# Three heads instead of two weighed on ScalarE, ahead of the bend

**Profiler page.** One profiled execution on the slowest core, in us unless ns is written; L12 is line 12 of the kernel. 1 busy time (PEld: TensorE's weight loads), 2 busy tenths in 40 slices (PEclk: granted clock), 3 DMA queues, 4 the chain that ended last, 5 costly groups with the idle time before them and its releaser, 6 DMA issues. The chain is left out here.

```text
span 1981.1 us, 36827 instructions
## 1 busy us (share of the span) xinstructions
PE 1408.6 (71%) x8139; PEld 954.0 (48%) x8139; DVE 1420.9 (72%) x3631; ACT 758.1 (38%) x2340; POOL 1109.8 (56%) x1237
## 2 busy tenths in 40 slices
PE   1755537767776776777737679888888888888830
PEld 0645436433333333333424456666666666666620
DVE  4778877855555555555835656888888888888888
ACT  0422226711111111111535634555555555555543
POOL 3255400067777777777145055767667676767243
PEclk9555555878777778777767789999999999999975
DMA  5567600277777777777343254666666666656321
GB/s 113 175 188 192 176 4 10 83 221 218 222 218 224 225 219 217 225 220 209 97 95 83 69 142 115 178 172 179 165 174 173 175 176 178 173 165 179 101 88 57
DMA packets 329527, 311.72 MB, mean 157 GB/s; under 512 B 172658, under 2 KB 266887, under 8 KB 328478
## 3 DMA queue, kind: packets, MB, share of 16 engines
q1 hardware_dynamic: 268221, 168.93, 29.9%
q0 software_dynamic: 45328, 123.85, 22.9%
q10 hardware_dynamic: 15808, 17.04, 2.6%
HBM read 230.84 MB, written 78.75 MB: 156 GB/s over the span
## 5 line engine op out<-in xcount | busy, mean ns | idle before, releaser
L1862 POOL DMA_INDIRECT arena<-l_table,src_idx x440 | 490.5, 1115 | 286.9 <-issue 121.3
L1199 POOL DMA_INDIRECT arena<-gcn_table,src_idx x440 | 421.2, 957 | 295.1 <-POOLq L1064 157.4
L1304 PE MATMUL banks<-arena,onehot 128*128 128x272 f32 x880 | 367.1, 547 | 159.1 <-DVE onehot L1315 63.0
L1350 DVE TENSOR_TENSOR acc<-acc,banks 128x272 f32 x440 | 192.7, 438 | 228.2 <-PE banks L1304 222.0
L1304 PEld LDWEIGHTS banks<-arena,onehot 128*128 128x128 f32 x880 | 193.4, 251 | 304.5 <-DVE onehot L1315 110.1
L2034 ACT ACTIVATE x<-banks 128x512 f32<-128x512 f32 (+1 forms) x233 | 138.9, 596 | 330.7 <-PE banks L1941 288.9
L1258 ACT ACTIVATE place_ring<-banks,ones 128x512 bf16<-128x512 f32 x110 | 75.6, 687 | 429.6 <-PE banks L1290 426.3
L1935 PE MATMUL banks<-xr_parts,place_ring 128*128 x1320 | 220.2, 278 | 25.5 <-issue 15.6
L2081 ACT ACTIVATE x<-arena,wbuf 128x64 f32<-128x64 f32 x880 | 222.2, 342 | 3.0 <-PE banks L2004 1.5
L2230 DVE TENSOR_TENSOR acc<-acc,banks 128x264 f32 x440 | 185.6, 422 | 49.7 <-PE banks L2004 31.4
L1941 PE MATMUL banks<-arena,ident 128*128 128x260 f32 x660 | 202.4, 389 | 0.0
(11 more groups left out here) (375 smaller groups left out, 2402.5 us busy)
## 6 DMA issues: line engine op xcount, KB each, us to landing
onehots_d<-onehot SPq DMA_DIRECT2D x110, 256.0 KB, 2.6
onehot<-onehots_d SPq DMA_DIRECT2D x56, 256.0 KB, 3.1
acc<-src_rows_d SPq DMA_DIRECT2D x110, 128.0 KB, 3.6
acc<-dst_rows_d SPq DMA_DIRECT2D x110, 128.0 KB, 4.2
places_d<-place_ring SPq DMA_DIRECT2D x110, 128.0 KB
place_ring<-places_d SPq DMA_DIRECT2D x110, 128.0 KB
place_ring<-attr_parts_d SPq DMA_DIRECT2D x440, 32.0 KB
x<-onehots_d SPq DMA_DIRECT2D x54, 256.0 KB
```

The lines of the kernel that those rows point to most:

```text
L1199: pool.indirect_dma_start(g_ring[:, t % RING, 0:FEAT], None, gcn_table, bass.IndirectOffsetOnAxis(ap=src_idx[:, t:t + 1], axis=0)).then_in ...
L1304: pe.matmul(bank[u % ACC_BANKS][:, 0:GCN_COLS], onehot[:, u, :], g_ring[:, u, :], start=True, stop=True).then_inc(summed1, 1)
L1350: dve.tensor_tensor(into, into, bank[t % ACC_BANKS][:, 0:GCN_COLS], ALU.add).then_inc(added1, 1)
L1862: pool.indirect_dma_start(slots[:, t % SLOTS, :], None, l3_table, bass.IndirectOffsetOnAxis(ap=src_idx[:, t:t + 1], axis=0)).then_inc(rows ...
```

**Timings so far.**

| | before |
|---|---|
| median of 3 runs | 1984.99 us (1981.01 to 1985.19) |
| profiled execution, time / span | 1983.63 / 1981.1 us |
| VectorE busy over the span | 1420.9 us (72%) |
| TensorE matmul busy | 1408.6 us (71%) |
| GpSimd busy | 1109.8 us (56%) |
| ScalarE busy | 758.1 us (38%) |

**Reference program.**

```python
x_l = (x @ W_l.T + b_l).reshape(n, HEADS, DIMS)
x_r = (x @ W_r.T + b_r).reshape(n, HEADS, DIMS)
s = x_l[src] + x_r[dst] + e_feat
s = leaky_relu(s, 0.2)
alpha = einsum('ehc,hc->eh', s, att)
ex = exp(alpha - segment_max(alpha, dst)[dst])
alpha = ex / (segment_sum(ex, dst)[dst] + 1e-16)
out = segment_sum(alpha[..., None] * x_l[src], dst)
```

**Change tried.** VectorE multiplies one head of a quad's rows instead of two, ScalarE three instead of two. ScalarE's multiplies move from the end of the even step to its beginning, ahead of the bend; the copy of the shares, which raises `beside3`, becomes a part of its own behind the bend and the own rows, and alone waits for `deposited3`.

```diff
-DVE_HEADS = 2
+DVE_HEADS = 1
...
                 def beside(q):
                     g, k = divmod(q, GQ)
                     act.wait_ge(exped3, g + 1)
-                    act.wait_ge(deposited3, g + 1)
                     if q == 0:
...
                             act.activation(weighted[:, t % 8, d], slots[:, t % SLOTS, d], ACT.Identity,
                                            scale=shares3[:, g % 2, 4 * k + j, hd:hd + 1])
+
+                def shares_beside(q):
+                    g, k = divmod(q, GQ)
+                    act.wait_ge(deposited3, g + 1)
                     act.copy(weighted[:, q % 2 * 4:q % 2 * 4 + 4, FEAT:OUT_COLS], shares3[:, g % 2, 4 * k:4 * k + 4, :]).then_inc(beside3, 1)
 
                 for s in range(LAST_STEP + 1):
+                    for q in quads_at(s, 18):
+                        beside(q)
                     if s < PAIR_STEPS:
                         bend(s)
                     for o in own_at(s, 1):
                         own_copy(o)
                     for o in own_at(s, 3):
                         own_bend(o)
+                    for q in quads_at(s, 18):
+                        shares_beside(q)
                     for g in groups_at(s, 17):
                         weights(g)
-                    for q in quads_at(s, 18):
-                        beside(q)
```

**Effect.** The kernel now needs 2.8% less time.

| | before | after |
|---|---|---|
| median | 1983.0 us (4 runs, 1980.52 to 1985.19) | 1925.93 us (4 runs, 1925.37 to 1929.54) |
| ratio, 95% interval | | 0.9722 [0.9704, 0.9740] |
| profiled execution, time / span | 1983.63 / 1981.1 us | 1926.42 / 1923.9 us |
| the loop: start of the first collecting matmul to start of the last sums | 1224.7 to 1856.7: 632.0 us | 1223.0 to 1799.2: 576.2 us |
| the drain: start of the last sums to start of the last collecting matmul | 47.2 us | 46.7 us |

The change is 57 us faster, 2.8%; the forecast was 22 us, with 1940 us as the lower end of its range. Of the span's 57.2 us, 55.8 lie in the stretch in which all four engines run the edge loop; the start moved by 1.7 us and the drain by 0.5.

The account below looks back on a forecast made before the run. No engine was taken as saturated; the engines hold each other up. Half of TensorE's 41 us of copy waits, with nothing gained in first quads and about 1 us lost in each of the last nine, gave about -22 us: 1963 us, range 1940 to 1984.

Parts of the forecast that it names:

- ScalarE's multiplies held up the collecting matmul, and fit in front of the bend: Edge stage, per quad: 3.03 us of ScalarE multiplies run in its idle gap of about 2.4 us before the even bend.
- the ceiling of the first part: TensorE's idle time before the collecting matmul, waiting for ScalarE's last copy: 30.0 us in 80 quads, 41 us in 110.
- I take half: Only half of the 41 us is counted, since part turns into waiting for VectorE's adds, relieved but still in order.
- the 28 us that VectorE saves by its lighter multiply: VectorE's multiply in the edge stage halves: about 0.25 us less per quad, 28 us over 110 quads.
- a bend that is late by 0.6 us: ScalarE's even bend comes roughly 0.6 us late with four more head multiplies per quad, but releases sums only two steps later.
- the copy behind the bend would do no harm: Only a single copy stands behind ScalarE's even bend, so the collecting matmul finds its rows some 2 us earlier.
- the first quad of each group gains nothing: In each group's first quad ScalarE's multiplies still follow the exponentials, so no gain there.
- The expected loss in the last nine quads: The last nine quads have no bends and pay about 1 us more on ScalarE each.
- The way to a slower end: 3.03 us overfill ScalarE's gap; late bend delays sums and VectorE's scaling: 0.2 us per quad lost, 2007 us; slower 0.15.

**Why the forecast had the direction and missed the size.**

The main cause of the 57 us is the order of ScalarE's list: its multiplies of a quad's rows moved from behind the even pair's bend, where TensorE's collecting matmul waited for them, into the idle time in front of it. With this new order alone, and both engines weighing two heads as before, the kernel took 1918.8 us against 1980.35, a gain of 61.5 us, more than that of the whole change (57 us). In that kernel's loop TensorE idled 32.5 us instead of 80.5. The other half of the change, one head moved from VectorE to ScalarE, cost 5 to 8 us more than it gave (ratio to before 0.9694 for the order alone, 0.9722 and 0.9734 for the whole change in two measurements).

- That ScalarE's multiplies held up the collecting matmul, and fit in front of the bend, was right. From 1350 to 1800 us TensorE's wait for ScalarE's last copy was 25.9 us before and 6.0 after, GpSimd's 33.8 and 3.4. With three heads on ScalarE in the old order the kernel took 2107.67 us, 1.16 us more per quad for 1.01 us more of multiplies behind the bend; of the 1.16 us, 0.83 are idle time of TensorE, and the rest is busy time at a lower mean granted clock (0.94 against 0.99 in the loop). So this chain, from the sums of the even pair by the bend and the multiplies to the collecting matmul, set the pace.
- The step that failed is the size of that term: "41 us in 110 [quads], the ceiling of the first part. I take half, since part of it turns into waiting for VectorE's adds". It was no ceiling, and the waits for the adds did not grow: the order alone gained 61.5 us, and with VectorE's work unchanged TensorE's wait for the adds fell from 21.2 to 6.7 us of 450. It belonged to the same loss, as VectorE in turn had waited for the late collecting matmul (17.6 us before, 1.0 in the new order). Both waits together give (30.0 + 22.4) x 110 / 80 = 72 us, the ceiling that should have stood there. It was not reached: the loop got 61.7 us shorter, of which 48.0 are idle time of TensorE (15.0 us of 450 before the collecting matmul are new and booked on no engine) and 13.7 busy time, at a mean granted clock of 0.99 before and 1.00 in the new order. How much of the 13.7 us is the clock was not separated.
- The forecast of 22 us is hardly more than half of 41, 20.5 us: the 28 us that VectorE saves by its lighter multiply have no term of their own in it.
- VectorE's lighter multiply was sized well (0.27 us measured, 0.25 forecast) but is a small gain, not part of the cause: in the new order it is worth 10 to 12 us of its 29, and in the old order no gain showed. With a VectorE multiply that makes up the difference (0.274 us per quad) put back into the changed kernel it took 1936.31 us; with ScalarE's third head left out altogether, so that the new order had VectorE's lighter load and ScalarE's old one, 1908.58 us.
- The cost of ScalarE's third head was seen only as a bend that is late by 0.6 us and harms nothing. It costs 17.5 us (new order, VectorE's load as before) to 19.3 us (changed kernel against the same without that multiply), more than VectorE's relief gives back. In the quad read in the trace, the first of a group, the bend started 1.65 us after its sums were done.
- That the copy behind the bend would do no harm was wrong as well: with the copy directly behind the multiplies, ahead of the bend, the kernel took 1917.01 us (ratio 0.9674 against 0.9734 and 0.9722 of the changed kernel), 10 to 12 us less. The collecting matmul waits for that copy, so behind the bend it can inherit a delay of the bend; this wait shows 3.4 us of the difference in 450 us, and the rest is not explained.
- That the first quad of each group gains nothing was nearly right: what is left of TensorE's wait for the copy, seven waits of 0.86 us from 1350 to 1800 us, lies in the first quads of every second group. The expected loss in the last nine quads did not show: start of the last sums to start of the last collecting matmul took 47.2 us before and 46.7 after.
- The way to a slower end, a late bend that loses 0.2 us per quad, did not decide the outcome, but its price was close: 17.5 to 19.3 us for the third head are 0.16 to 0.18 us in each of 110 quads. It was outweighed by the order's gain. Whether its mechanism is the one at work is not shown.

The Trainium skill, in "Perfetto Trace Analysis", section Identifying the Most-Contended Engine, finds the bottleneck by occupancy and advises to optimize the engine with the highest one first. Here the measurement differs: relieving VectorE, the busiest by the profile (72% of the span, with TensorE at 71%), gained 10 to 12 us in the new order, while reordering ScalarE, the least busy of the four (38%), gained 61.5. The advice of the Trainium skill on the same page, section Optimization Strategies, to optimize the engines that TensorE idles for where they block the critical path, is the one that the trace bears out: TensorE's 25.9 us of waiting for ScalarE's copy were gone in the new order.

**What to carry to other kernels.**

When several in-order engines hold each other up and none is saturated (here 54 to 87% busy), look for the chain that goes from one engine through a second and back to the first, and move work out of the stretch between the two: its place in the list was worth 61.5 us here, its length on the busier engine 10 to 12. For the ceiling of a gain add up all the waits of the engine that idles before the same instruction, whatever they are booked on: a wait is booked on the releaser that came last, and in one quad here a second one had come only 0.26 us sooner. The sum of two waits was 72 us, one of them alone 41, and 61.5 were gained. Keep the instruction that raises the flag next to the work that it announces: the copy that was left behind the bend cost 10 to 12 us.

**What was not expected of the hardware.**

VectorE busy 94.3 us of 100 was not yet the one bound: in the kernel with the new order alone TensorE waited only 6.7 us of 450 for its adds, and taking 29 us of work off VectorE there, with that head left out, gained 11. And in the slow kernel with three heads in the old order, where TensorE was busy 79.3 of 100 us, its mean granted clock from 1500 to 1600 us was 0.93, a mean over both levels (2.4 and 1.2 GHz); the same stretch shows 1.00, the upper level, in the kernels before (86.7 us busy) and after (93.5). Over its loop the mean is 0.94 against 0.99 before, and TensorE was busy 35.4 us longer with the same matmuls. So a part of that kernel's 127 us may be the clock, which was not separated.
